# Filler matrix products in TensorE's waits of a four-layer graph network

### What is the reference?

```python
x = _layernorm(x + _L0_gnn_ref(x, adj, ...))   # 3 rounds: adj @ v, concat, W1, relu, W2
x = _layernorm(x + _L1_gnn_ref(x, adj, ...))   # attention, 8 heads, and an output attention
x = _layernorm(x + _L2_gnn_ref(x, adj, W))     # normalised adjacency @ x, then W
x = _layernorm(x + _L3_gnn_ref(x, adj, ...))   # attention, edge score = leaky(e_src + e_dst)

# one attention (_L1): h = x @ W; s = (h @ h.T) * graph; s == 0 -> -1e16
#                      a = softmax(s); out = a @ h + b
# _L3: e = adj * leaky_relu(e_src[:, None] + e_dst[None, :]); softmax(e) @ h + bias
```

### What does the change do?

A table `FILL` gives, for some steps, a number of products of the constant `m_st` (128x128) with itself as a 128x512 operand. PE runs them at the end of the step's instructions, into bank 7 (bank 3 for the first two steps). More of them stand ahead of the stream. Nothing reads what they write. The wait for `s_mst`, which says that `m_st` is written, moves up.

`FILL` gives 7 products to the last step before O 7, 3 to each step of O 7, L 6 and L 7 and of the four steps after each of them, and for the last two graphs 26 to the step of `PROP_W` (L991), 3 to `X_TR` (the transposes after L995) and 5 to `EDGE` (L1007).

```diff
+FILL = {0: 5, 1: 2}
+for g in range(T * AT_PAIR["O", OPAIRS - 1], STEPS_ALL - 5 * T):
+    if kind(g // T) or kind(g // T - 1):
+        FILL[g] = 3
+FILL[T * AT_PAIR["O", OPAIRS - 1] - 1] = 7
+for table, n in ((PROP_W, 26), (X_TR, 3), (EDGE, 5)):
+    FILL[next(g for g in table if table[g] == OPAIRS - 1)] = n
...
+            def keep_busy(bank, n):
+
+                for _ in range(n):
+                    pe.matmul(bank[:, :], m_st[:, 0, :], m_st[:, :, :].rearrange("p a k -> p (a k)"), start=True, stop=True)
+
+            pe.wait_ge(s_mst, 2)
+            keep_busy(banks[1], 7)
             for s in range(SLOTS):
                 pe.wait_ge(s_l0_ev[s], GROUPS0 * (B // 2 // SLOTS))
...
-            pe.wait_ge(s_mst, 2)
             sides(0)
+            keep_busy(banks[3], 5)
             features(0)
...
             pe.wait_ge(s_hw, 16 * (1 + HEADS))
+            keep_busy(banks[3], 2)
             reader4, reader5 = (s_w3t, 1), (s_ust, 2)
             reader6, reader7 = (h_xl, 1), (h_al, 1)
             for g in range(STEPS_ALL):
...
+                if g in FILL:
+                    if g >= T * AT_PAIR["H", PAIRS - 1]:
+                        pe.wait_ge(*reader7)
+                    keep_busy(banks[7] if g >= T * AT_PAIR["H", PAIRS - 1] else banks[3], FILL[g])
```

### What does the profiler show before the change?

How to read it: one execution, slowest core, us unless ns; L and a number is a source line. 1 busy time by engine, 2 the same in 40 slices (tenths; PEclk the granted TensorE clock), 3 DMA queues, 4 the chain that set the end, 5 groups by cost and what they waited for, 6 DMA issues and landing times. The chain is left out here.

```text
span 1487.5 us, 25574 instructions
## 1 busy us (share of the span) xinstructions
PE 1372.9 (92%) x7535; PEld 738.1 (50%) x7535; DVE 1164.2 (78%) x2605; ACT 1041.3 (70%) x2463; POOL 434.6 (29%) x1086
## 2 busy tenths in 40 slices
PE   5999889999999999999999999999999999999755
PEld 5675545454545554454554545454545544554332
DVE  3324389998898888898989898988898889886534
ACT  3212278888887887788878887887788877876433
POOL 1020034343333332343233323333233323331100
PEclk9999889999999999999999999999999999999676
DMA  8000000000000000001000000010000100010000
GB/s 153 17 1 0 0 11 19 16 22 16 15 19 19 15 30 15 9 22 29 23 8 22 30 22 9 15 37 16 8 23 22 30 9 18 13 37 15 22 15 14
DMA packets 44344, 31.28 MB, mean 21 GB/s; under 512 B 31904, under 2 KB 33440, under 8 KB 44208
## 3 DMA queue, kind: packets, MB, share of 16 engines
q1 hardware_dynamic: 42224, 28.99, 7.2%
q10 hardware_dynamic: 1984, 0.66, 0.2%
HBM read 27.24 MB, written 2.39 MB: 20 GB/s over the span
## 5 line engine op out<-in xcount | busy, mean ns | idle before, releaser
L730 ACT ACTIVATE pr<-ex,ng 128x512 f32<-128x512 f32 x576 | 411.7, 718 | 190.5 <-POOL ng L550 157.2
L1275 DVE CUSTOM_DVE_ANT_0 sc<-bank,A 128x512 f32<-128x512 f32 x576 | 373.4, 686 | 118.8 <-PE bank L913 96.8
L1317 DVE SCALAR_TENSOR_TENSOR ex<-sc 128x512 f32<-128x512 f32 x576 | 371.6, 687 | 0.0
L696 ACT COPY pT_all<-bank 128x512 f32<-128x512 f32 x640 | 339.7, 582 | 32.4 <-PE bank L790 31.8
L790 PE MATMUL bank<-ident,pr 128*128 128x128 f32 x2560 | 353.8, 282 | 7.4 <-ACT pT_all L696 7.4
L790 PEld LDWEIGHTS bank<-ident,pr 128*128 128x128 f32 x2560 | 281.7, 143 | 137.6 <-issue 105.7
L545 POOL TENSOR_SCALAR pb<-mx 128x2 f32<-128x2 f32 x288 | 139.2, 483 | 684.7 <-DVE mx L1275 661.0
L1038 PE MATMUL bank<-pT_all,xd 128*64 128x512 f32 x1024 | 262.8, 613 | 0.0
L909 PEld LDWEIGHTS bank<-x_st_all,hr 64*128 64x128 f32 x512 | 48.2, 184 | 222.5 <-issue 149.9
L909 PE MATMUL bank<-x_st_all,hr 64*128 64x512 f32 x512 | 128.9, 500 | 24.5 <-DVE mx L1275 24.3
L546 POOL TENSOR_SCALAR pn<-mx 128x2 f32<-128x2 f32 x288 | 144.7, 502 | 0.0
(11 more groups left out here) (174 smaller groups left out, 1637.7 us busy)
## 6 DMA issues: line engine op xcount, KB each, us to landing
hb<-rc_rows SPq DMA_DIRECT2D x128, 128.0 KB, 2.9
ed_bc<-ed_rows SPq DMA_DIRECT2D x16, 256.0 KB, 3.3
G<-in_x_dram SPq DMA_DIRECT2D x4, 512.0 KB, 9.7
X<-in_x_dram SPq DMA_DIRECT2D x4, 512.0 KB, 6.8
out_dram<-X SPq DMA_DIRECT2D x32, 64.0 KB, 2.1
A<-in_adj_dram SPq DMA_DIRECT2D x4, 256.0 KB, 5.0
rc_rows<-rrow SPq DMA_DIRECT2D x64, 4.0 KB
v_st_all<-in_L_gnn_Wh_dram ACTq DMA_DIRECT2D x4, 128.0 KB, 6.4
```

The lines of the kernel that those rows point to most:

```text
L696: act.copy(pT_all[:, n % 2, h, :, tq * P:(tq + 1) * P], banks[2 + h][:, :].rearrange("p (m c) -> p m c", m=T)).then_inc(h_pt, 1)
L730: act.activation(pr[:, 2 * f + h, :], (sc if kind(j) == "L" else ex)[:, 2 * f + h, :], ACT.Exp, bias=ng2[:, f, h:h + 1], scale=GROW if kin ...
L1275: dve.tensor_tensor_reduce(sc[:, 2 * f + h, :], banks[h][:, :], A[:, t, :], 1.0, LOWEST, ALU.mult, ALU.max, mx2[:, f, h:h + 1]).then_inc(h ...
L1317: dve.scalar_tensor_tensor(out=ex[:, 2 * f + h, :], in0=sc[:, 2 * f + h, :], scalar=0.0, in1=sc[:, 2 * f + h, :], op0=ALU.is_equal, op1=AL ...
```

### How fast was the old version?

| what | value |
|---|---|
| time, median of 3 runs (lowest to highest) | 1484.03 us (1481.16 to 1487.94) |
| the profiled execution: its time, its span | 1489.32 us, 1487.5 us |
| PE busy | 1372.9 us (92%) |
| DVE busy | 1164.2 us (78%) |
| ACT busy | 1041.3 us (70%) |
| POOL busy | 434.6 us (29%) |
| mean granted TensorE clock, of full speed | 0.966 |

### What was expected?

One chain of dependent work (scores, DVE, ACT, transposes, value product, norm), with PE at every turn, was taken to set the tail's end. Gains less 2.5 us of filler cost summed to about 10.5 us: 1474 us, range 1467 to 1481 us.

### Did it help?

The edit hardly moved the run time (-0.3%).

The changed kernel takes 1480.95 us (median of 20 runs, 1478.3 to 1484.89) against 1484.05 us for the kernel before (median of 20 runs, 1481.16 to 1488.29). The ratio is 0.997, with a 95% interval of 0.9961 to 0.998. So it is faster by 3.1 us by the medians and by some 4.5 us by the ratio, where about 10.5 us were forecast. The profiled execution took 1483.3 us, with a span of 1481.4 us.

What follows compares the result with a forecast made beforehand.

Steps and rivals of the forecast that it cites:

- Three fillers inside each value product and others in steps without a wait cost 2.5 us: Three value products and steps without a wait: fillers there were forecast to take back 2.5 us of the gain.
- three to a step fit, as most steps wait longer: Steps of the last attentions: the 72 fillers, three to a step, take 0.7 us a step, less than most waits.
- The clock stays at 2.4 GHz behind the waits: Tail: work put into PE's long waits keeps the clock at 2.4 GHz, where it fell to 1.2 GHz behind 7.74 us.
- a filler cost what was said: Each filler costs 0.23 us at full clock, so 26 take 6.1 us of the 7.74 us wait.
- L 7 gives 6 us: L 7: edge product and two or three score steps about 0.95 us each, value product 6.31 to 3.7 us; some 6 us.
- O 7 gives 2.5 us: O 7: three slow score steps and transposes at full clock give back 2.5 us.
- L 6 gives 1.5 us, and 1 us in its value product: L 6: 1.5 us instead of 3, as only three products fill its 3.17 us wait; 1 us in its value product.
- The start gives 2 us: Start of the stream: fillers behind the convolution and in the first steps give 2 us.
- The way to the other side: Clock falls anyway, the 26 overrun their wait by 3.5 us, steps' fillers delay scores 5 us: 1492 us; slower given 0.04.

### Why was the prediction right in direction and wrong in size?

Forecast were 1474 us and, as the likeliest, faster by over 0.5%. Measured were 1480.95 us and a ratio of 0.997: a third of a per cent. The places below are the last three attentions of the stream, O 7, L 6 and L 7. In each, PE makes four steps of scores, transposes the last tiles, waits, and runs the value product; `z` transposes follow a value product, and `X` transposes open L 7's stage. 72 fillers stand there, three to a step, 24 to each attention.

**The main cause: fillers that stand in the chain take back what other fillers give.** With the 18 fillers ahead of and between the parts of the last three value products left out, and all else as in the change, the kernel took 1475.28 and, run again, 1475.09 us (ratios 0.9931 and 0.9937). In its trace the stretches behind the last transposes are 1.3 us shorter in O 7, 1.6 us in L 6 and 1.7 us in L 7: together 4.5 us. With all 72 left out it took 1480.86 us (0.9967), the same as the change. So the other 54, in the score steps and the two steps behind them, give about 5 us, and the 18 take about 5 us back. The rest of the change (the fillers at the start, 7 ahead of O 7, 26 in the longest wait, 3 and 5 behind it) brings what was measured.

**"Three fillers inside each value product and others in steps without a wait cost 2.5 us": the step that failed, by half.** It cost 4.5 us in the traces and about 5 us by the times. Three fillers inside a value product, 0.9 us, were seen. What was not seen is that two steps lie between the last transposes and the value product, with no other work for PE in the second of them. Their fillers come one behind the other: in L 7 six, 1.57 us from 1463.41 to 1464.98, in a wait that had 0.7 us. The rule "three to a step fit, as most steps wait longer" counted the wait once per step, but the program has waits per dependence. This is about 2 us of the 6 us by which the sum of 10.5 us was too large; the terms for O 7 (1.4 us too large) and for the start (0.4 to 1.6 us too large), below, are the rest of what shows in more than one trace.

**"The clock stays at 2.4 GHz behind the waits": right for the most part.** In the tail the granted clock went from 0.71 to 0.95; score products went from 2.08 to 1.13 us, and a filler cost what was said, 6.16 us for 26.

**"L 7 gives 6 us": right in size, in part by other places than thought.** From the `X` transposes to the `z` transposes it went from 35.4 to 30.9 us, 4.4 us, and the 1.7 us for the fillers around its value product, which the forecast counts apart, make that 6.1 us. The edge product and what is around it gave 2.2 us (from the `X` transposes to the first scores 7.27 us before, 5.04 us after). But 0.9 us of that was lost again: the second scores wait for DVE, and DVE for the row that DMA broadcasts, so PE's wait ahead of them went from 0.96 to 3.00 us, and the faster first scores gained nothing. From the second scores on to the value product 1.5 us came back, and in the value product itself 1.6 us, net of the fillers there.

**"O 7 gives 2.5 us": mis-sized.** From its first scores to L 6's first scores it went from 24.4 us (1374.42 to 1398.80) to 24.6 us (1372.72 to 1397.36): nothing. Without the 18 fillers it was 23.3 us (1368.69 to 1392.02), so PE's faster pieces give 1.1 us there. The rest goes into waits: ahead of the fourth scores PE waits 1.53 us for DVE where it waited 0.67 us, and from the third scores to the fourth it is 4.2 us at either clock.

**"L 6 gives 1.5 us, and 1 us in its value product": a little too small.** Net of its fillers its stretch from the first scores to the `z` transposes went from 27.7 to 26.0 us (1398.80 to 1426.47, 1397.36 to 1423.31), and with the 1.6 us that the fillers around the value product cost it gave 3.3 us. In the traced execution the adjacency product behind it ran at the lower clock and lost 1.5 us again. The forecast has no term for this, and the kernel without the 26 fillers, with the same instructions up to there, shows the product at full clock.

**"The start gives 2 us": mis-sized.** From the convolution's last transposes to the first value product it gave 0.4 us in the change's trace, as the clock fell at 183 us all the same and five fillers of 2.35 us then held the second scores. So it did in three more traces with the same fillers there. In two others the clock stayed up, and it gave 1.6 us. With only the start's fillers in the kernel the times (ratio 0.999, 0.9977 to 1.0004) do not tell its gain from nothing.

**The way to the other side** (the clock falls, and the 26 overrun their wait) did not happen: the 26 ended 1.8 us ahead of the transposes that follow. They were worth less than thought, though: without them the small fillers had the clock up again within 6.6 us, and the kernel took 1481.31 us (0.9981, interval 0.9965 to 0.9997).

### What carries over to other kernels?

Work that only keeps TensorE's clock up belongs where TensorE waits, and it should be no longer than that wait: here 54 such products in and just behind the score steps gave about 5 us, and 18 of the same around the value products cost as much. Count a wait between two instructions of the chain, not per step of the program, as the fillers of empty steps pile up ahead of the next real one. And a gain on TensorE is read at the next wait behind it: where another engine or a transfer sets that wait, as with the broadcast row, the faster product only makes the wait longer. Where single executions differ by as much as the change is worth, as here, a stretch is to be compared in several traces before its length is put down to the change.

### What did the runs show of the hardware that was not expected?

Where the clock falls differs from execution to execution of the same instructions. The five fillers of the first step took 2.35 us in one trace and 1.43 us in another; the last adjacency product took 4.6 us in the trace of the change and 3.0 us in another with the same instructions up to it. The traced executions of the kernel before and of the change both have two falls in mid-stream that none of the five other traces has: the granted clock was 0.71 and 0.66 from 220 to 225 us, and 0.89 and 0.73 from 935 to 940 us. The stretches around them are 1.6 and 1.2 us longer than in the five. So both traces are of slow executions (1489.32 us against a median of 1484.05 us, and 1483.3 us against 1480.95 us). No run here shows what decides where the clock falls. The Trainium skill, in "TensorE: Matmul & The Clock Gate", Part 1, section "The HAM clock gate (the "warmup" mystery)", says of the ramp at a kernel's start that the number of slow products varies from run to run of one kernel; here falls in mid-kernel vary, too.

The time of the kernel before goes with its clock. Of 29 runs of it on one chip, the 19 with a mean granted clock of 0.966 to 0.969 took 1485.6 to 1488.4 us, and the 10 with 0.973 to 0.976 took 1480.1 to 1484.1 us. That the clock's falls are the cause of this spread is likely but was not isolated.
